# Routing stage of an attention and mixture-of-experts layer: x resident, Newton root, scores in 32x64 array tiles

### What does this kernel compute?

```python
x = x + _L0_xattn_ref(_layernorm(x), ctx_512, ctx_512)   # 64 x 64 tokens of 256; 32 heads of 8, 8 KV heads
x = x + _L0_ffn_ref(_layernorm(x), gate_w, w_gate, w_up, w_down)
# xattn: scores = einsum('bkgsd,bktd->bkgst', qh, kh) * scale; softmax; einsum('bkgst,bktd->bkgsd', attn, vh)
# ffn:   probs = softmax(x @ gate_w); w, sel = top_k(probs, 8); w /= sum(w); every token goes to its 8 of 32
#        experts; y = (silu(x @ w_gate[e]) * (x @ w_up[e])) @ w_down[e]; the weighted y are added up per token
```

### Which lines change?

x is loaded once, in six groups of tiles, into the buffer that later holds x plus attention; the reloads of x for the queries and for the residual go. The first norm of all tiles is taken on VectorE by those groups in the first frames, with its powers on GpSimd. The reciprocal root of the second norm is made on VectorE from an integer first guess and three Newton steps, 11 instructions with the shift, ahead of the second half's row maximum. Queries and keys are no longer split: two transposes each, scores as whole float32 matmuls with 32 rows by 64 columns of the array. The two loads of constants are issued from ScalarE. The lines of the diff that start with " #" only say which part follows.

```diff
 # SBUF: x_q, x_r, q_parts, k_parts, ident_r go; q_t and k_t shrink
-        q_parts = sb("q_parts", [P, 8, 2, 4, 16], F32R)
-        k_parts = sb("k_parts", [P, 4, 2, 2, 4 * D], F32R)
-        q_t = [sb(f"q_t{i}", [P, 8, 3 * S], F32R) for i in range(2)]
-        k_t = [sb(f"k_t{i}", [P, 8, 4, S], F32R) for i in range(2)]
+        k_wide = sb("k_wide", [P, E])
+        q_t = [sb(f"q_t{i}", [P, 2, P]) for i in range(2)]
+        k_t = [sb(f"k_t{i}", [P, 2, 2, 4, S]) for i in range(2)]
...
+GROUPS = ((0, 1), (1, 4), (4, 8), (8, 16), (16, 24), (24, 32))
 # SyncE
+            def load_x(g):
+                first, end = GROUPS[g]
+                sp.dma_start(x1[:, first * E:end * E].rearrange("p (i e) -> p i e", e=E),
+                             xf[first * P:end * P, :].rearrange("(i p) e -> p i e", p=P)).then_inc(x_in[g], 16)
+            load_x(0)
             frame(Step(-2, 1, 2))
+            load_x(1)
             frame(Step(-1, 0, 2))
+            load_x(2)
+            load_x(3)
             frame(Step(-1, 1, 2))
+            load_x(4)
+            load_x(5)
 # GpSimd: the powers of the first norms before its frames, none in them
+            for g, (first, end) in enumerate(GROUPS):
+                pool.wait_ge(var1_made, g + 1)
+                pool.tensor_tensor(rstd1[:, first:end], var_eps1[:, first:end], half[:, first:end],
+                                   ALU.pow).then_inc(rstd1_made, 1)
...
-                    send(u, 0, sent_first)
-                    pool.tensor_tensor(rstd[:, lo:hi], var_eps[:, lo:hi], half[:, lo:hi],
-                                       ALU.pow).then_inc(rstd_made, 1)
-                    send(s.at(-4), sent_first, K)
+                    send(u, 0, K)
 # ScalarE
-                    for jj in range(2):
-                        last = act.copy(key_view(jj, 0), key_source(k, jj))
-                    last.then_inc(k_hi, 1)
+                    act.copy(k_wide[:, :].rearrange("t (j g d) -> t j g d", j=KV, g=G),
+                             key_source(k)).then_inc(k_spread, 1)
...
-                    for jj in range(2):
-                        last = act.copy(q_parts[:, :, jj, 0:4:2, :], query_source(jj))
-                    last.then_inc(q_hi, 1)
...
                     for g in range(4):
-                        last = act.activation(k_t[k][:, :, g, :], k_turn_p.rearrange("r (x t) -> r x t", t=S),
+                        last = act.activation(k_t[k][:, :, :, g, :].rearrange("r u b t -> r (u b) t"),
+                                              k_turn_p.rearrange("r (x t) -> r x t", t=S),
                                               ACT.Copy, scale=cc("gmask")[:, g:g + 1])
...
+                    act.copy(q_t[front.r][:, :, :].rearrange("r u t -> r (u t)"), q_turn_p).then_inc(q_copied, 1)
 # VectorE: keys_low and queries_low go; first_norms(g) runs for g = 0 before and for g = 1 to 5 at the end of
 # its frames -2 to 2; the root of the second norm
+                def first_norms(g):
+                    first, end = GROUPS[g]
+                    dve.wait_ge(x_in[g], 16)
+                    for i in range(first, end):
+                        dve.bn_stats(stats1[:, i, :], x1[:, i * E:(i + 1) * E]).then_inc(stats1_made, 1)
+                    dve.wait_ge(stats1_made, end)
+                    for i in range(first, end):
+                        dve.bn_aggr(mean_var1[:, i, :], stats1[:, i, :]).then_inc(aggr1, 1)
...
-                    dve.tensor_scalar(var_eps[:, lo:hi], mean_var[:, lo:hi, 1], EPS, None,
-                                      ALU.add).then_inc(var_made, 1)
+                    dve.tensor_scalar(var_eps2[:, :], mean_var2[:, 1:2], EPS, None, ALU.add).then_inc(root_step, 1)
+                    dve.tensor_scalar(neg_half[:, :], mean_var2[:, 1:2], EPS, -0.5, ALU.add,
+                                      ALU.mult).then_inc(root_step, 1)
+                    dve.wait_ge(root_step, done_steps + 1)
+                    dve.tensor_scalar(root[0][:, :].bitcast(I32), var_eps2[:, :].bitcast(I32), -0.5, ROOT0, ALU.mult,
+                                      ALU.add).then_inc(root_step, 1)
+                    for i in range(NEWTON):
...
+                        dve.wait_ge(root_step, done_steps + 3 + 2 * i)
+                        dve.scalar_tensor_tensor(out=excess[:, :], in0=root[i][:, :], scalar=neg_half[:, 0:1],
+                                                 in1=root[i][:, :], op0=ALU.mult, op1=ALU.mult
+                                                 ).then_inc(root_step, 1)
+                        dve.wait_ge(root_step, done_steps + 4 + 2 * i)
+                        dve.scalar_tensor_tensor(out=root[i + 1][:, :], in0=excess[:, :], scalar=1.5,
+                                                 in1=root[i][:, :], op0=ALU.add, op1=ALU.mult
+                                                 ).then_inc(root_step, 1)
+                    dve.wait_ge(root_step, done_steps + steps)
+                    dve.scalar_tensor_tensor(out=shift2[:, :], in0=mean_var2[:, 0:1], scalar=-1.0,
+                                             in1=root[NEWTON][:, :], op0=ALU.mult, op1=ALU.mult
+                                             ).then_inc(shift2_made, 1)
 # TensorE
-                    for n in range(4):
-                        jp, gp = 2 * u + n // 2, n % 2
-                        for b in range(2):
-                            last = pe.matmul(scores_p[u][:, 2 * P * n:2 * P * (n + 1)],
-                                             q_t[s.r][:, 2 * jp + gp, S * b:S * b + P],
-                                             k_t[s.r][:, 2 * jp + b, :, :].rearrange("r g t -> r (g t)"),
-                                             start=(b == 0), stop=(b == 1))
+                    for hi in range(2):
+                        for jp in (2 * u, 2 * u + 1):
+                            strip = slice(32 * jp, 32 * jp + 32)
+                            at = 4 * P * (jp % 2) + 2 * P * hi
+                            for b in range(2):
+                                last = pe.matmul(scores_p[u][S * b:S * b + S, at:at + 2 * P],
+                                                 q_t[s.r][strip, hi, S * b:S * b + S],
+                                                 k_t[s.r][strip, hi, b, :, :].rearrange("r g t -> r (g t)"),
+                                                 start=True, stop=True)
...
-                    for n in range(4):
-                        last = pe.matmul(k_turn_p[:, n * P:(n + 1) * P],
-                                         k_parts[:, n, :, :, :].rearrange("t jj p w -> t (jj p w)"),
-                                         ident_r[:, :], start=True, stop=True)
+                    for u in range(2):
+                        last = pe.transpose(k_turn_p[:, u * P:(u + 1) * P], k_wide[:, u * P:(u + 1) * P], ident)
...
-                    turn_q(0)
-                    turn_q(1)
+                    for u in range(2):
+                        last = pe.transpose(q_turn_p[:, u * P:(u + 1) * P], q_n[:, u * P:(u + 1) * P], ident)
```

More of the change, by code:

```diff
@@ L43 @@
 EPS = 1e-5
+ROOT0 = float(0x5F3759DF)
+NEWTON = 3
+GROUPS = ((0, 1), (1, 4), (4, 8), (8, 16), (16, 24), (24, 32))
 SCALE = float(D) ** -0.5
@@ L63, in constants @@
     c[:, CONST_COLS["tri"]] = p < np.arange(P)
-    c[:, CONST_COLS["gmask"]] = 2 * (p // 64) + (p % 16) // 8 == np.arange(4)
+    c[:, CONST_COLS["gmask"]] = (p % 32) // D == np.arange(4)
     c[:, CONST_COLS["ebase"]] = np.arange(NX) * REGION
@@ L119, in run_frames, with group_of @@
         frame(Step(n // ring, n % ring, ring))
+def group_of(tile):
+    return next(g for g, (first, end) in enumerate(GROUPS) if first <= tile < end)
 def due(value):
     return not isinstance(value, int) or value > 0
-def at_most(value, most):
-    return min(value, most) if isinstance(value, int) else value
 def load_values(nc, engine, values, most):
@@ L191, in build @@
         sb = allocate(phase_a)
-        x_q = [sb(f"x_q{i}", [P, E]) for i in range(2)]
-        x_r = [sb(f"x_r{i}", [P, E]) for i in range(2)]
         ctx_t = [sb(f"ctx_t{i}", [P, KV * D]) for i in range(2)]
@@ L206, in build @@
         att = sb("att", [P, E])
[L207 to L212, removed]
+        stats1 = sb("stats1", [P, NT, 6])
+        mean_var1 = sb("mean_var1", [P, NT, 2])
+        var_eps1 = sb("var_eps1", [P, NT])
+        half = sb("half", [P, NT])
+        rstd1 = sb("rstd1", [P, NT])
+        shift1 = sb("shift1", [P, NT])
+        stats2 = sb("stats2", [P, 6])
+        mean_var2 = sb("mean_var2", [P, 2])
+        var_eps2 = sb("var_eps2", [P, 1])
+        neg_half = sb("neg_half", [P, 1])
+        root = [sb(f"root{i}", [P, 1]) for i in range(NEWTON + 1)]
+        excess = sb("excess", [P, 1])
+        shift2 = sb("shift2", [P, 1])
         x2_t = sb("x2_t", [P, 2, P])
@@ L270, in build @@
         scores_p = [bank(0, 2), bank(2, 2)]
-        k_turn_p = bank(4)
-        q_turn_p = [bank(5), bank(4)]
+        k_turn_p = bank(4)[:, 0:2 * P]
+        q_turn_p = bank(5)[:, 0:2 * P]
```

(151 more changed lines are left out.)

33 lines of the change are left out of this document (5 added, 28 removed).

### What does the profiler show before the change?

The page is one execution under the profiler, slowest core; times in us unless marked ns, Lnnn a source line. Parts: engine busy times, 40 slices in busy tenths (PEclk is TensorE's granted clock), DMA queues, the critical chain, the costliest instruction groups (busy, mean ns, idle before and its releaser), DMA issues.

```text
span 999.9 us, 25313 instructions
## 1 busy us (share of the span) xinstructions
PE 762.5 (76%) x6318; PEld 700.5 (70%) x6319; DVE 591.9 (59%) x2350; ACT 518.4 (52%) x1155; POOL 602.7 (60%) x618
## 2 busy tenths in 40 slices
PE   4888988888987888421999999999999999960000
PEld 4877887887886877410999989898999999950000
DVE  4777777777777777440444444444444435427996
ACT  5667667667667666100555655555555555530000
POOL 1026667667667676772466667676766676763543
PEclk9989778779779789655999999999999999985555
DMA  4457767677777687368565666566666666619995
GB/s 123 139 168 236 234 234 240 228 229 239 234 233 239 230 259 245 115 168 221 168 198 179 203 190 197 178 200 189 196 188 197 188 183 195 197 31 423 421 421 236
DMA packets 142586, 214.70 MB, mean 215 GB/s; under 512 B 49058, under 2 KB 105644, under 8 KB 138416
## 3 DMA queue, kind: packets, MB, share of 16 engines
q1 hardware_dynamic: 109872, 134.79, 42.8%
q0 software_dynamic: 26112, 72.53, 20.2%
q10 hardware_dynamic: 6528, 6.63, 2.2%
HBM read 98.61 MB, written 119.44 MB: 218 GB/s over the span
## 4 chain that ended last, share of the span: by engine, by line
PE 41%; DMA 9%; DVE 3%; issue 2%; ACTq 1%; POOL 1%; SPq 0%; ACT 0%; POOLq 0%; DVEq 0%
PE psum L1153 19%; PE psum L1163 12%; DMA part<-parts 7%; PE psum L1142 6%; PE psum L1171 3%; DMA table<-pad_row 2%; ACTq L668 1%; DVE part L1005 1%; DVE part L1001 1%; DVE total L1011 0%; POOL table L515 0%; DMA rows<-table 0%; ACTq L135 0%; POOL parts L553 0%; PE psum L1107 0%
## 5 line engine op out<-in xcount | busy, mean ns | idle before, releaser
L553 POOL DMA_INDIRECT parts<-y,targets x288 | 283.7, 985 | 155.8 <-issue 109.0
L515 POOL DMA_INDIRECT table<-row,slot x256 | 251.3, 982 | 88.1 <-issue 84.8
L1153 PE MATMUL psum<-w_gu,x_t 128*128 x1152 | 213.0, 328 | 0.0
L982 DVE SCALAR_TENSOR_TENSOR inner<-gated,weight,psum 128x96 f32<-128x96 f32 x288 | 77.5, 311 | 189.8 <-ACT gated L682 189.8
L1153 PEld LDWEIGHTS psum<-w_gu,x_t 128*128 128x128 f32 x1152 | 184.9, 191 | 0.3
L1163 PE MATMUL psum<-w_dn,h_t 96*128 x576 | 148.4, 379 | 1.9 <-ACT h_t L695 1.9
L690 ACT COPY y<-psum 128x512 f32<-128x512 f32 x144 | 84.4, 586 | 83.8 <-PE psum L1163 81.3
L1142 PE MATMUL psum<-con,rows 128*128 128x128 f32 x576 | 88.1, 276 | 35.2 <-DMA rows<-table 32.1
L1163 PEld LDWEIGHTS psum<-w_dn,h_t 96*128 96x128 f32 x576 | 105.3, 190 | 10.3 <-issue 2.4
L676 ACT COPY x_t<-psum 128x512 f32<-128x512 f32 x144 | 85.4, 593 | 47.0 <-PE psum L1142 46.5
L1032 PE MATMUL psum<-k_t,q_t 128*128 128x256 f32 x512 | 95.5, 341 | 0.0
(11 more groups left out here) (107 smaller groups left out, 1080.4 us busy)
## 6 DMA issues: line engine op xcount, KB each, us to landing
rows<-table SPq DMA_DIRECT2D x288, 148.5 KB
parts<-zeros SPq DMA_DIRECT2D x32, 1024.0 KB
part<-parts SPq DMA_DIRECT2D x32, 1024.0 KB, 14.0
parts<-y,targets POOLq DMA_INDIRECT x288, 2.4
x_q<-x SPq DMA_DIRECT2D x32, 128.0 KB
x_r<-x SPq DMA_DIRECT2D x32, 128.0 KB
table<-row,slot POOLq DMA_INDIRECT x256
out<-done ACTq DMA_DIRECT2D x8, 512.0 KB, 14.4
```

The lines of the kernel that those rows point to most:

```text
L515: pool.indirect_dma_start(out=table[:, :], out_offset=bass.IndirectOffsetOnAxis(ap=slot[u.r][:, k:k + 1], axis=0), in_=row[u.r][:, :], in_ ...
L553: pool.indirect_dma_start(out=parts[:, :], out_offset=bass.IndirectOffsetOnAxis(ap=targets[s.r][:, i:i + 1], axis=0), in_=y[s.slot(4)][:, ...
L1153: last = pe.matmul(gu_p[s.slot(2)][:, 2 * I * i:2 * I * (i + 1)], x_t[s.slot(2)][:, i, c, :], w_gu[:, c, bass.ds(at * (2 * I), 2 * I)], st ...
```

### How fast was the old version?

| | |
|---|---|
| time, median of 3 (lowest to highest) | 1005.31 us (1003.29 to 1007.33) |
| the profiled execution: its own time, its span | 1001.78 us, 999.9 us |
| 120 to 360 us of the routing stage: TensorE / VectorE / ScalarE / GpSimd busy | 204.27 / 186.32 / 162.61 / 164.91 us of 240 |
| granted TensorE clock there, share of DMA | 0.82 to 0.85, 0.69 to 0.73 |
| instructions on GpSimd in the same 240 us (9 a tile: 8 sends, 1 pow) | 175 |
| VectorE first bn_stats and bn_aggr of one tile (L802, L814) | 0.424 and 0.176 us |
| ScalarE per tile: 2 casts to q_t (L659), 2 to q_parts (L632), 4 masked copies to k_t (L647) | 608, 403, 693 ns each |
| one whole-float32 matmul of 256 columns (expert stage, L1163): busy over count | 148.4 us / 576 |
| idle engines between the stages (440 to 475 us), DMA share | TensorE busy 2.94 us, 0.93 |

### What was expected?

No engine is full; a loop through VectorE paces the routing frame. From 1005 us, 34 us come off (1.2 us over 28 full frames) and 5 us are added for the first norms: 976 us, range 945 to 1006.

### Faster or slower?

The edit cost 6.3% of the run time.

| | before | after |
|---|---|---|
| median of the runs (lowest to highest) | 1004.71 us (1003.29 to 1007.33) | 1067.09 us (1065.53 to 1067.48) |
| ratio, 95% interval | | 1.0628 (1.0584 to 1.0672) |
| the profiled execution: its own time, its span | 1001.78 us, 999.9 us | 1065.53 us, 1063.7 us |
| first to last transposes of s_sub, 32 tiles | 21.2 to 410.8 us: 389.6 us | 16.4 to 482.1 us: 465.7 us |
| last of them to the first matmul of the expert stage | 61.0 us (to 471.8) | 56.6 us (to 538.7) |

The kernel became slower by 6.3%. The span grew by 63.8 us: 76.1 us more in the 32 frames, less 4.8 us at the start, 4.4 us between the stages and 3.1 us in all that follows. Some executions of a kernel took over 1.5% longer than its shortest, and every ratio here is of the others alone.

The account below looks back on a forecast made before the run.

Parts of the forecast that it names:

- What paces the frame: Routing stage: a loop through VectorE sets the pace; less waiting takes 1.2 us off, frame 11.4 us, 34 us over 28 frames.
- The rival: Routing scores: tiles do not overlap and 1.2 GHz comes more often; frame 13.1 us, 1021 us; slower by over 0.5%: 0.09.
- The clock half: Routing stage, part of the slower case: a less busy TensorE is granted 1.2 GHz more often; no size of its own.
- The overlap half: Routing scores, part of the slower case: array tiles do not overlap; eight float32 matmuls one after the other take 2.1 us.
- Scores as whole float32: Routing scores on TensorE: eight whole float32 matmuls at 0.26 us each take 2.1 us, less if tiles overlap, against 1.20 us.
- VectorE's sum: VectorE per routing frame: 1.9 us of work removed, 1.7 us added by eight more dependent instructions; its work hardly changes.
- First norms up front: Start of routing: first norms of 32 tiles, 19 us, move into the first frames' VectorE idle time; 5 us charged.
- floor of 10.3 us a frame: GpSimd in the routing stage: without the power, eight sends and their issue leave it about 10.3 us a frame.

### Why was the prediction wrong?

The main cause of the 62 us is TensorE's clock. The change leaves TensorE with matmuls at which the chip grants 1.2 GHz for the whole routing stage. Eight transposes of 128x128 take 1.95 us in every frame, where before they took 1.09 us in some stretches and 1.97 us in others. At 1.2 GHz TensorE is the longest engine: the frame is 14.61 us, and all but 1.03 us of its chain of waits is TensorE. Two kernels show it. The matmul part of the change alone, with the old norms and loads, took 1062.57 us and had the same frame, 14.62 us. And the full change with 16 useless full-array matmuls added to every frame took 983.09 us in the profiled run (983.09 to 1013.25 us over ten runs), 54 to 84 us less than without them: its frames with the transposes at 1.04 to 1.09 us took mostly 10.5 to 11.1 us, and one in which they took 1.97 and 1.92 us took 14.59 us. With the same 16 matmuls on 32 rows by 64 columns of the array, where the granted clock was 0.59 from 120 to 280 us, it took 1058.3 us. Which half of the matmul part, the fewer transposes or the small score tiles, leaves TensorE at 1.2 GHz stays open.

- **What paces the frame.** I said that a loop through VectorE sets the pace and would go on to do so, with a frame of 11.4 us, 34 us less over the stage. This is the step that failed: the 32 frames took 76.1 us more (465.7 against 389.6 us), and TensorE paced them. It carried durations at 2.4 GHz over to a TensorE with other work, as if the clock were a property of the stage. Before, the granted clock was 0.82 to 0.85 there, so it was already coming and going, at 85% busy; that row should have been read as a warning. With the clock up the step holds in part: in the kernel with the 16 full-array matmuls a frame through which VectorE worked almost without a wait took 10.61 us, and the average was 11.5 us, although that kernel has more work than the one that I priced.
- **The rival had the mechanism, but not its size.** As the strongest way to a slower kernel I named tiles that do not overlap together with 1.2 GHz granted more often, a frame of 13.1 us and 1021 us in all; slower had a chance of 9%. The clock half came true in every frame, not in more frames. The overlap half was not needed: the tiles overlap well. A loss of this kind has a bound: price all matmuls of a frame at the slow durations. Transposes of s_sub 2 x 1.95, attention 2 x 1.90, scores 2 x 1.98, six other transposes in three pairs, 0.69, 0.69 and 0.64, logits 1.06, counts 0.21 and the 0.69 us that TensorE waits for the exponential make 15.6 us, less 0.1 us of overlap at each of some ten joints: 14.6 us. The durations of the s_sub transposes, of attention, of a pair of transposes and of the logits at 1.2 GHz stand in the trace of before (1.97, 1.90, 0.69 and 1.06 us); those of the scores in tiles, 1.98 us, only in the trace of after.
- **Scores as whole float32.** I took 0.26 us for a 256-column matmul and 2.1 us for eight. The profile counts two records for each float32 matmul that is not a transpose (576 for the 288 of the expert stage), so one takes 0.52 us and eight would take 4.1 us one after the other, an estimate. In tiles, eight took 1.09 us at 2.4 GHz (in the kernel with the 16 full-array matmuls), by that estimate 3.8 times faster. They go to four positions of the array, two strips of rows by two halves of columns, and so short a time leaves room only for several at once. The price of one was wrong and the tiles more than made up for it; in the change itself, at 1.2 GHz, eight took 1.98 us. The Trainium skill, "TensorE: Matmul & The Clock Gate", part 3, measures 3.07 times for four row tiles with 512 columns streamed; in this trace, with row and column tiles and 256 columns, it is more, 3.8 times.
- **VectorE's sum.** The instructions from variance to shift, ten and not the eleven named with the change, took 1.9 us (213.27 to 215.15 us) where two of 0.15 us stood before: 1.6 us more, and I had charged 1.7 us. Right, and without effect: VectorE waits 2.7 us a frame for the logits.
- **First norms up front.** I charged 5 us. The full change is 4.5 us slower than its matmul part alone, and its first send to the table is at 75.5 us against 67.6 us. One group of eight tiles held VectorE from 56.06 to 61.57 us before the next row maximum. In the profiled runs the 32 frames took 465.7 us against 459.0 us with the matmul part alone, 6.7 us more at the same steady frame. So the size was about right, though the 4.5 us are the sum of everything in the change but its matmul part, and no run prices the first norms by themselves.
- **GpSimd.** Its floor of 10.3 us a frame still adds up (eight sends at 0.97 us and 0.30 us of issue make 10.2 us) but was out of reach: it idles 7.1 us of 14.6 us a frame, the issue included.

What stays open is what the Newton root and the resident x do with the old matmuls. With the split operands and full-array scores put back the kernel took 1081.1 to 1106.89 us, and 1046.60 us once the keys' subtraction stood ahead of the root. Both had long waits of VectorE once a loop round (22.2 us in all in the second) that neither the kernel before nor the change has.

### What carries over to other kernels?

Before pricing a change that makes TensorE's work lighter, find out from durations, not only from the granted clock, in which part of the stage it runs at 2.4 GHz, and price the new frame at both levels: if TensorE is the longest engine at 1.2 GHz, less work can cost more than it saves. A cheap test is to add matmuls on the full array that nobody reads; if the other matmuls get shorter and the kernel faster, the clock is what is missing. An experiment that undoes one part should also be looked at for new waits of its own, such as those at a loop's turn, before its time is taken as the price of what was kept.

### What did the runs show of the hardware that had not been expected?

- The granted clock in the records can read 1.00 for a stage that runs at 1.2 GHz throughout: eight transposes took 1.95 us at a record of 1.00, and 1.97 us at a record of 0.50 in a kernel with the same frames.
- TensorE busy 96% of the time by the profile (76.57 of 80 us) stayed at 1.2 GHz, while at 85% busy before it was granted 0.82 to 0.85 on average. With 16 added matmuls a frame on the full array the clock was 0.89 to 0.91 from 120 to 280 us, with the same 16 on a tile of 32 rows by 64 columns 0.59.
- Two kernels whose loop has more VectorE instructions (2611 in the whole run, against 2350 and 2480) showed waits of up to 5.6 us, about one a round, that no semaphore ended; in the kernels before and after the longest of this kind was 0.5 us.
